# Loads of x ahead of the queue's waits, in a kernel of cross-attention and a mixture of experts

**Trace summary.** How to read it: one execution, slowest core, us unless ns; L and a number is a source line. 1 busy time by engine, 2 the same in 40 slices (tenths; PEclk the granted TensorE clock), 3 DMA queues, 4 the chain that set the end, 5 groups by cost and what they waited for, 6 DMA issues and landing times.

```text
span 669.6 us, 8712 instructions
## 1 busy us (share of the span) xinstructions
PE 590.8 (88%) x2842; PEld 421.7 (63%) x2842; DVE 357.8 (53%) x702; ACT 282.3 (42%) x421; POOL 186.3 (28%) x143
## 2 busy tenths in 40 slices
PE   1897989779898985159999999999999999999994
PEld 1453545345455544038888888888888888888883
DVE  5777766766666886844343454344543336442312
ACT  2675555546474762224332334343434343333310
POOL 4545444445444422340003033030050030320002
PEclk9998878979696995559999999999999999999998
DMA  4522222222231131342325144333253341542001
GB/s 120 173 64 80 79 85 90 94 80 94 87 102 49 49 110 48 126 125 67 123 71 180 64 152 162 125 110 104 99 195 118 125 125 63 188 156 96 1 1 63
DMA packets 46600, 67.73 MB, mean 101 GB/s; under 512 B 8560, under 2 KB 25072, under 8 KB 46576
## 3 DMA queue, kind: packets, MB, share of 16 engines
q1 hardware_dynamic: 42736, 54.84, 24.7%
q0 software_dynamic: 3840, 12.59, 5.6%
HBM read 54.70 MB, written 12.64 MB: 101 GB/s over the span
## 4 chain that ended last, share of the span: by engine, by line
PE 59%; DVE 4%; issue 3%; DMA 1%; POOL 1%; POOLq 0%; ACT 0%; DVEq 0%; SPq 0%
PE two L1415 27%; PE four L1445 9%; PE four L1442 9%; PE four L1444 9%; PE two L1268 1%; DVE junk L1037 1%; PE four L1258 1%; PE bank_t L1296 1%; DMA x_got<-x2n_dram,idx_all 1%; POOL w_lo L524 1%; PE two L1280 1%; DMA p_inv<-inv_dram 0%; PE bank_t L1403 0%; PE bank_m L1403 0%; DVE onehot L1124 0%
## 5 line engine op out<-in xcount | busy, mean ns | idle before, releaser
L750 ACT ACTIVATE h_f<-two 128x512 f32<-128x512 f32 x64 | 38.3, 599 | 230.8 <-PE two L1415 230.8
L1198 DVE TENSOR_TENSOR h_lo<-h_f,h_hi 128x512 fp32r<-128x512 f32 x64 | 44.2, 690 | 125.3 <-ACT h_hi L751 125.3
L1415 PE MATMUL two<-xt_hi,w_hi 128*128 (+1 forms) x256 | 102.9, 402 | 0.7 <-ACT xt_hi L739 0.7
L1415 PE MATMUL two<-xt_hi,w_lo 128*128 (+1 forms) x256 | 101.3, 396 | 0.0
L1445 PE MATMUL four<-w_hi,h_lo 128*128 128x512 f32 x256 | 100.5, 393 | 0.0
L1442 PE MATMUL four<-w_hi,h_hi 128*128 128x512 f32 x256 | 100.5, 392 | 0.0
L1444 PE MATMUL four<-w_lo,h_hi 128*128 128x512 f32 x256 | 100.4, 392 | 0.0
L1415 PE MATMUL two<-xt_lo,w_hi 128*128 (+1 forms) x256 | 100.2, 393 | 0.0
L468 POOL TENSOR_TENSOR rnorm<-ss_max,power 128x8 f32<-128x8 f32 x32 | 64.6, 2019 | 92.1 <-DVE ss_max L799 90.9
L644 ACT ACTIVATE prob<-four,rnorm 128x512 f32<-128x512 f32 x128 | 77.7, 688 | 26.0 <-POOL rnorm L468 12.1
L1168 DVE TENSOR_TENSOR w_lo<-raw,w_hi 128x2048 fp32r<-128x2048 f32 x30 | 68.8, 2293 | 23.3 <-ACT w_hi L677 23.3
(11 more groups left out here) (174 smaller groups left out, 773.7 us busy)
## 6 DMA issues: line engine op xcount, KB each, us to landing
raw<-in_L_ffn_W SPq DMA_DIRECT2D x64, 512.0 KB, 3.9
x_all<-in_x SPq DMA_DIRECT2D x16, 256.0 KB, 2.8
c_sb<-in_ctx SPq DMA_DIRECT2D x16, 256.0 KB, 2.7
out<-x_all SPq DMA_DIRECT2D x16, 256.0 KB, 2.0
x2n_dram<-x2n SPq DMA_DIRECT2D x16, 256.0 KB, 2.0
p_inv<-inv_dram SPq DMA_DIRECT2D x30, 128.0 KB, 2.9
few<-p_sum SPq DMA_DIRECT2D x30, 2.0 KB, 2.2
cst<-in_consts SPq DMA_DIRECT2D x1, 354.5 KB, 4.5
```

The costliest lines, as they stand in the source:

```text
L750: nc.scalar.activation(h_f[m % 2][:, :], z_ps[m % 2][:, :], ACT.Gelu)
L1198: nc.vector.tensor_tensor(h_lo[m % 2][:, :], h_f[m % 2][:, :], h_hi[m % 2][:, :].bitcast(F32), ALU.subtract).then_inc(h_split, 1)
L1415: return nc.tensor.matmul(z[:, :], w_part[c][:, w], x_k, start=start, stop=stop)
```

**Timings so far.**

| What | Before |
|---|---|
| Median of 3 runs | 669.14 us (667.49 to 669.82) |
| Profiled execution, its own time | 671.37 us |
| Its span in the trace | 669.6 us |
| TensorE busy | 590.8 us (88%) |
| VectorE busy | 357.8 us (53%) |
| ScalarE busy | 282.3 us (42%) |
| GpSimd busy | 186.3 us (28%) |
| 180 to 195 us: TensorE, VectorE busy; granted clock | 15.00, 10.36 us; 0.92 |
| 195 to 210 us: the same | 12.13, 10.80 us; 0.76 |
| 330 to 670 us (experts): the same | 330.74, 134.21 us; 0.99 |

**Computes.**

```python
def xattn(q, k, v):                     # h = 8 heads over axis 1
    qn, kn = l2norm(q), l2norm(k)
    qk = 5.0 * einsum('bhdq,bhdk->bhqk', qn, kn)
    return einsum('bhqk,bhdk->bhdq', softmax(qk), v)
x = x + xattn(layernorm(x), ctx, ctx)
f = layernorm(x)
logits = f @ Wg + bg                    # top 2 of 4 experts, softmax
for i in range(4):                      # the 512 best tokens of expert i
    tok = f[sel_idx]
    out = out.at[sel_idx].add(gelu(tok @ W1[i]) @ W2[i] * p)
return x + out
```

**Patch.** The load of a unit's x and the load of its context become two functions. The load of x waits for the previous load on its own semaphore, and no longer for `xn_done`; it stands one unit earlier in the queue, ahead of the waits for keys and values, the spreading of inverses and the stores. The load of the context keeps its waits and its place.

```diff
-            def load_next(u):
-                n = number(u)
-                sp.wait_ge(xn_done, n - 1)
+            def load_next_x(u):
+                sp.wait_ge(x_in[u[1]], 16 * u[0])
                 load_x(u)
+
+            def load_next_c(u):
+                n = number(u)
                 sp.wait_ge(k_split, n - 1)
                 sp.wait_ge(v_ready, n - 1)
                 load_c(u)
 
-            load_next((1, 0))
-            load_next((1, 1))
+            load_next_x((1, 0))
+            load_next_x((1, 1))
+            load_next_c((1, 0))
+            load_next_c((1, 1))
+            load_next_x((2, 0))
+            load_next_x((2, 1))
             for c in range(RAW_BUFS):
                 load_chunk(0, c)
 
-            load_next((2, 0))
+            load_next_c((2, 0))
             spread_inverse((0, 0))
             end = UNITS // 2 - 1
             with sp.Fori(2, end) as h:
-                load_next((h, 1))
+                load_next_x((h + 1, 0))
+                load_next_c((h, 1))
                 spread_inverse((h - 2, 1))
                 store_unit((h - 2, 0))
-                load_next((h + 1, 0))
+                load_next_x((h + 1, 1))
+                load_next_c((h + 1, 0))
                 spread_inverse((h - 1, 0))
                 store_unit((h - 2, 1))
-            load_next((end, 1))
+            load_next_c((end, 1))
```

More of the change, by code:

```diff
@@ L417, in spread_inverse @@
                                  ).then_inc(inv_in, 16)
-            def load_next(u):
+            def load_next_x(u):
+                sp.wait_ge(x_in[u[1]], 16 * u[0])
+                load_x(u)
+            def load_next_c(u):
                 n = number(u)
-                sp.wait_ge(xn_done, n - 1)
-                load_x(u)
                 sp.wait_ge(k_split, n - 1)
```

**Estimate beforehand.** VectorE's wait on loads of x was taken to make a unit 15.19 us; without it 12.0 to 12.3 us, saving 29 to 32 us in ten units, perhaps 2 more. 669.1 less 32 gave 637 us, range 628 to 648.

**After the run.** Faster: a run takes 5.7% less time than it did.

| What | Before | After |
|---|---|---|
| Median | 668.32 us (667.19 to 669.82, 4 runs) | 629.94 us (629.46 to 631.49, 4 runs) |
| Ratio | 1 | 0.9428 (95% interval 0.9401 to 0.9456) |
| Profiled execution, its span | 669.6 us | 628.0 us |
| 60 to 200 us: TensorE, VectorE busy | 122.65, 97.49 us | 138.37, 126.08 us |
| The same stretch: granted clock | 0.85 | 1.00 |

The account below looks back on a forecast made before the run.

Parts of the forecast that it names:

- the saving of 32 us: Whole kernel: 29 to 32 us from ten attention units, perhaps 2 us from the first; 669.1 less 32 is 637.
- VectorE sets the pace of attention, not TensorE: Attention stage: VectorE, executing in order, sets the unit of 15.19 us, 11.76 us its own work, the rest waiting.
- The wait on the load of x comes from its place behind the store of x2n: Ahead of VectorE's statistics: the load queues behind stores awaiting x2n; 37.3 us in ten waits, 3.71 us in one unit.
- One tile holds the x of all units, so nothing else has to come free and the wait vanishes: Loads of x one unit earlier: x_all holds all units, so the transfer wait should vanish from all ten units.
- TensorE's stalls before the transposes of x_norm go too, and its slow stretches fill: TensorE in attention: 18.9 us of stalls in six should vanish, and stretches at dropped clock should fill.
- What remains is TensorE's pace, and two engines at equal pace lose something, so a unit will last 12.0 to 12.3 us: Attention units after the change: TensorE needs 11.69 us, VectorE 11.76 us; with handover loss, 12.0 to 12.3 us.
- The saving is 2.9 to 3.2 us in each of ten units, and 2 us in the first ones: Attention units: 29 to 32 us over ten, perhaps 2 us in the first, where fewer waits are exposed.
- More loads ahead of the loads of the context could hold up the keys: Attention queue: later context loads delay rounding of keys while lower-clock TensorE is the limit; about 673 us; slower 0.02.

**Why the prediction was right, and where it was short.**

The forecast was 637 us with 628 to 648, and 629.94 us was measured: the direction and the mechanism held, the saving of 32 us was too small by 6 us.

- **VectorE sets the pace of attention, not TensorE.** Right. With 2.7 us of matmuls added to TensorE in each of ten units the old kernel took 669.5 us beside 668.3 us, while its granted clock rose from 0.85 to 1.00. With about 4.04 us of additions put on VectorE in each of ten units, where the wait had stood, the new kernel took 670.4 us beside 629.9 us.
- **The wait on the load of x comes from its place behind the store of x2n.** Right. With the load moved past the queue's wait for x2n alone the kernel took 645.3 us, and VectorE's mean wait in ten units fell from 3.73 to 1.26 us. With only the semaphore exchanged and the old place kept it took 670.4 us, beside 669.4 us for the kernel before.
- **One tile holds the x of all units, so nothing else has to come free and the wait vanishes.** Right: from 45.2 us in 14 waits to 4.8 us in 2.
- **TensorE's stalls before the transposes of x_norm go too, and its slow stretches fill.** Right: from 21.6 us in 7 waits to 2.7 us in 1, and the granted clock in 60 to 200 us from 0.85 to 1.00.
- **What remains is TensorE's pace, and two engines at equal pace lose something, so a unit will last 12.0 to 12.3 us.** This is the step that failed. The last nine units average 11.79 us, and that is VectorE's own work. No such loss appeared: less its wait, the unit was 11.81 us before (15.57 less 3.76), 11.81 us with the load moved past the wait for x2n (13.04 less 1.23) and 11.79 us after.
- **The saving is 2.9 to 3.2 us in each of ten units, and 2 us in the first ones.** Mis-sized for the same reason and one more: I took the old unit from one interval of 15.19 us, where nine average 15.57 us. Ten intervals gave 36.25 us, 3.6 us each; the first units gave 2.64 us where I had said 2.
- **More loads ahead of the loads of the context could hold up the keys.** This way to a slower kernel did not come: the load of the context still follows the load of x by 0.70 us (67.93 to 68.63) and is not waited for in the units of the loop; ScalarE waits for a load of the context once, 2.1 us, where it was 2.2 us before.

The prediction was silent on why the semaphore had to change as well. With the new place and the old wait on xn_done, the semaphore that counts the normalised x, the kernel took 654.7 us: in the new place that wait ends only after x_norm, and in the meantime it holds back the small transfer of the softmax sums, for which VectorE then waits 23.2 us in eleven times. The place alone is worth 15 us, the semaphore alone nothing, both together 38.4 us.

The main cause is this: VectorE idled 3.73 us in each of ten units, and less in the two before them, for a load that was issued behind its own last result. The change took 40.4 us of such idling away (45.2 less 4.8), and the kernel became 38.4 us faster.

TensorE's clock was not the cause in these ten units, but it is not free everywhere. Behind the last load of x TensorE sets the pace, and in the profiled execution of the kernel before its granted clock was 0.50 in 203 to 213 us; one unit there took 14.97 us, where it is 11.17 us at full clock in the kernel after. That execution took 671.4 us, 3 us above the median. How often a run of the kernel before loses time there, and how much of that is in its median, stays open.

On busy shares, the Trainium skill, "Perfetto Trace Analysis", "Identifying the Most-Contended Engine", says that matmul busy time is not a good measure of how close TensorE is to its limit and that MFU (its arithmetic as a share of its peak) and the busy share of weight loads should be taken, while occupancy is a fair measure for VectorE. The trace of the kernel before agrees: in 60 to 200 us weight loads were 67.71 of 140 us (48%), VectorE 97.49 us (70%), though matmuls were 122.65 us (88%).

**What to carry to other kernels.**

Look for waits of an engine on a transfer that is issued only after that same engine's last result: here such a wait came back in each of ten units, 3.73 us each, while the DMA engines were 26% busy, and it hid behind a second engine that looked busier. When a load is moved ahead in a queue, look at its own wait as well, since in the new place it can be true later than in the old one and then holds all that stands behind it. A busy TensorE at a reduced clock may still have slack, and work added to it shows that, if it is less than the slack: 2.7 us a unit cost nothing here, while 5.35 us a unit cost 13 us in all and left the question open.

**What the runs showed of the hardware.**

An addition on VectorE with both inputs in SBUF slowed when GpSimd worked beside it. This was seen with five additions (128x512, f32) put ahead of the statistics in each of ten units of the kernel after. Their median was 0.68 us and the longest took 1.79 us, and in every unit it was the second of the five that slowed. GpSimd's remainder of the keys, which ran at the same time, went from a median of 1.29 us to 1.66 us. So the five additions took 4.09 us, where 3.25 us had been worked out. The additions, as a summary of their line (shortest, median and longest in ns):

```profile
L974 DVE TENSOR_TENSOR key_w<-cst x40: 677/682/1790, 55.4 to 200.8; 128x512 f32<-128x512 f32 x40
```

The Trainium skill, "SBUF — State Buffer", "Who interferes with whom", says that a VectorE instruction with two SBUF inputs contends with a GpSimd instruction that reads SBUF, and that the order of issue decides which of the two is blocked. The trace agrees: GpSimd's instruction began 0.16 us after the first addition (118.66, 118.82) and grew by 0.37 us, and the second addition began behind it and grew by 1.11 us. In the kernel after, the instruction at this place is the statistics, with one input, and it keeps its 0.69 us beside GpSimd.
